# Cross-attention with top-k: batches 1 to 3 prepared among the first two groups of scores, their second key part rounded by GpSimd

## What was changed

The preparation of batch 0 stays ahead of the scores, in another order. That of batches 1 to 3 is spread over groups 0 and 1: between the evictions on VectorE, between the counts on ScalarE, between the score products on TensorE. The buffers are laid out anew so that they lie beside the scores in use. GpSimd splits the queries of batches 1 to 3, rounds their second key part, subtracts for the third, and writes their search starts. Keys are evicted once, straight to their first bf16 part, with a bias that takes the mean key out; the residual is taken from PSUM. With the mean gone from the keys, the shift of a score tile is 0.5 deviations, where it was one deviation less the mean. The diff, cut to its core:

```diff
-SHIFT = 1.0
+SHIFT = 0.5
...
 @block.sync
-            for b in range(B):
...
+            query_rows(0)
+            key_rows(0)
+            sp.wait_ge(s_pout[0], stored(0))
+            sp.wait_ge(s_cset, 1)
+            stacked(0)
+            stacked(1)
+            inputs(2)
...
+                if s <= 1:
+                    query_rows(s + 1)
+                    key_rows(s + 1)
+                if s == 0:
+                    inputs(3)
                 if s >= 1:
                     highest(s - 1)
+                if s == 1:
+                    query_rows(3)
+                    key_rows(3)
...
 @block.gpsimd
-            pool.wait_ge(s_st0, B)
+            def query_parts(b):
+
+                pool.wait_ge(s_qf, b + 1)
+                if b >= 2:
+                    pool.wait_ge(s_pout[b % 2], stored(b - 2))
+                q, (q0, q1, q2), r = qf[b % 2], qp[b % 2], qres[b % 2]
+                pool.tensor_copy(q0, q)
+                pool.drain()
+                pool.tensor_tensor(r, q, q0, ALU.subtract)
+                pool.drain()
+                pool.tensor_copy(q1, r)
+                pool.drain()
+                pool.tensor_tensor(q2, r, q1, ALU.subtract).then_inc(s_qp, 1)
+
+            def key_remainder(b):
+
+                pool.wait_ge(s_kr, b + 1)
+                pool.tensor_copy(kp[b % 2][1], kres[b])
+                pool.drain()
+                pool.tensor_tensor(kp[b % 2][2], kres[b], kp[b % 2][1], ALU.subtract).then_inc(s_kp, 1)
+
+            def search_starts(b):
+
+                pool.wait_ge(s_sg, b + 1)
...
+                pool.tensor_scalar(by_t(unit), s, SLOPE, None, ALU.mult)
...
+                pool.drain().then_inc(s_st0, 1)
+
+            query_parts(1)
+            pool.wait_ge(s_st0, 1)
 
             for s in range(1, NG):
                 g = s - 1
                 first_step(g, 0)
                 first_step(g, 1)
+                if g == 0:
+                    key_remainder(1)
+                    search_starts(1)
                 after_first(g)
                 second_step(g, 0)
+                if g == 0:
+                    query_parts(2)
                 second_step(g, 1)
                 after_second(g)
                 third_step(g, 0)
+                if g == 0:
+                    key_remainder(2)
                 third_step(g, 1)
+                if g == 0:
+                    search_starts(2)
                 highest(g)
+                if g == 0:
+                    query_parts(3)
+                    key_remainder(3)
+                    search_starts(3)
...
 @block.scalar
-                    act.activation(kf[b % 2], psf[:, 0:NK], ACT.Identity, bias=bkc[:])
-                    act.activation(kp[b % 2][0], psf[:, 0:NK], ACT.Identity, bias=bkc[:]).then_inc(s_kc, 1)
...
+            def key_first(b):
...
+                act.activation(kp[b % 2][0], ps_keys(b), ACT.Identity, bias=kbias[b % 2][:]).then_inc(s_kc, 1)
...
+            counts(0, 0, 0)
+            key_first(1)
+            input_deviation(2)
+            score_deviation(1)
+            count(0, 0, 2)
+            count(0, 0, 3)
+            input_T(2)
+            counts(0, 1, 0)
+            counts(0, 1, 1)
+            key_first(2)
+            score_deviation(2)
+            counts(0, 2, 0)
+            input_deviation(3)
+            counts(0, 2, 1)
+            input_T(3)
+            counts(0, 3, 0)
+            counts(0, 3, 1)
+
+            counts(1, 0, 0)
+            key_first(3)
+            score_deviation(3)
+            counts(1, 0, 1)
+            for r in range(1, 4):
+                counts(1, r, 0)
+                counts(1, r, 1)
...
 @block.tensor
-            pe.wait_ge(s_st0, B)
...
+            moments(1)
+            input_T(1)
+            values(1, 0, 8, s_va)
+            moments_by_k(1)
+            queries(1)
             scores(0, 0)
-
-            for s in range(NG):
+            covariance(1)
+            values(1, 8, KC, s_vb)
+            scores(0, 1)
+            spread(1)
+            variance(1)
+            keys(1)
+            scores(0, 2)
+            moments(2)
+            input_T(2)
+            scores(0, 3)
...
 @block.vector
-                    dve.tensor_tensor(kp[b % 2][2], kres, kp[b % 2][1], ALU.subtract).then_inc(s_kp, 1)
...
+            def key_residual(b):
+                dve.wait_ge(s_kc, b + 1)
+                dve.scalar_tensor_tensor(kres[b], ps_keys(b), kbias[b % 2][:], kp[b % 2][0],
+                                         ALU.add, ALU.subtract).then_inc(s_kr, 1)
...
+            evict(0, 0)
+            mask_covariance(1)
+            copy_values(1, 8, KC, s_vb, s_vbc)
+            evict(0, 1)
+            copy_spread(1)
+            copy_variance(1)
+            x_statistics(2)
+            key_residual(1)
+            evict(0, 2)
+            norm_x(2)
+            copy_moments(2)
+            evict(0, 3)
+            copy_values(2, 0, 8, s_va, s_vac)
+            copy_moments_by_k(2)
+            scale_queries(2)
+            evict(1, 0)
+            mask_covariance(2)
+            copy_values(2, 8, KC, s_vb, s_vbc)
+            evict(1, 1)
+            copy_spread(2)
+            copy_variance(2)
+            key_residual(2)
+            evict(1, 2)
+            x_statistics(3)
+            norm_x(3)
+            copy_moments(3)
+            copy_values(3, 0, 8, s_va, s_vac)
+            evict(1, 3)
...
+            key_residual(3)
```

More of the change, by code:

```diff
@@ L84, in build @@
         y = [sb(f"y{i}", [P, NK]) for i in range(2)]
-        drop = [sb(f"drop{i}", [P, NK], BF16) for i in range(G)]
+        drop_all = sb("drop", [P, G, NK + 1], BF16)
+        drop = [drop_all[:, k, 0:NK] for k in range(G)]
         signs = sb("signs", [P, G, NK], mybir.dt.int8)
@@ L136, in build, with __init__, take @@
         row1 = sb("row1", [1, P])
-        eps5, eps12 = sb("eps5", [P, 1]), sb("eps12", [P, 1])
+        eps5 = sb("eps5", [P, 1])
         ps = es.enter_context(nc.psum_tensor("ps", [P, 8, 512], F32))
         psf = ps[:].rearrange("p a b -> p (a b)")
+        class Room:
+            def __init__(self, *areas):
+                self.areas, self.used = areas, [0] * len(areas)
+            def take(self, n, dt=F32):
+                for i, area in enumerate(self.areas):
+                    if self.used[i] + n <= area.shape[1]:
+                        at = self.used[i]
+                        self.used[i] += n
+                        return area[:, at:at + n] if dt == F32 else area[:, at:at + n].bitcast(dt)
+                raise AssertionError("no room")
+        set_a = Room(arena[:, SN:SN + 2 * PN], drop_all[:].rearrange("p k n -> p (k n)").bitcast(F32))
+        set_b = Room(arena[:, 2 * G * NK:SN], heads_q[:], parts[0][:])
+        sets = [set_a, set_b]
+        wq, wk, wv, bvb, blocks = (set_a.take(D) for _ in range(5))
+        cT = [r.take(NK) for r in sets]
+        cx = [r.take(KC * (D + 1)).rearrange("p (c d) -> p c d", c=KC) for r in sets]
+        kp = [[r.take(NK // 2 + 1, BF16)[:, 0:NK] for _ in range(3)] for r in sets]
+        qres = [r.take(L) for r in sets]
+        qp = [[r.take(L // 2, BF16) for _ in range(3)] for r in sets]
+        var, sig = ([r.take(QT * H).rearrange("p (t h) -> p t h", t=QT) for r in sets] for _ in range(2))
+        stats = [r.take(QT * 6).rearrange("p (t s) -> p t s", t=QT) for r in sets]
+        agg = [r.take(QT * 2).rearrange("p (t s) -> p t s", t=QT) for r in sets]
+        rstd = [r.take(QT) for r in sets]
+        kb = [r.take(1) for r in sets]
+        xin = [r.take(QT * D).rearrange("p (t d) -> p t d", t=QT) for r in sets]
+        xnT = [r.take(L) for r in sets]
+        qf = [r.take(L) for r in sets]
+        t1, krow, nkrow = ([r.take(D) for r in sets] for _ in range(3))
+        gram = [r.take(D + 1) for r in sets]
+        xn, zq = xin, qres
+        cov = [a[:, 0:D] for a in gram]
+        kbias = [sb(f"kbias{i}", [P, 1]) for i in range(2)]
+        kres = [arena[:, G * NK:G * NK + NK]] + [cT[b % 2] for b in range(1, B)]
         used = [0]
@@ L150, in carve @@
             return a
[L152 to L180, removed]
         T = QT * P
@@ L242, in build @@
         s_w = sem("s_w")
-        s_pin = [sem(f"s_pin{i}") for i in range(2)]
+        s_pct = [sem(f"s_pct{i}") for i in range(2)]
+        s_px = [sem(f"s_px{i}") for i in range(2)]
+        s_pcx = [sem(f"s_pcx{i}") for i in range(2)]
         s_va = sem("s_va")
@@ L344, in ps_x, with ps_keys, stored @@
             return ps[:, bank_x(x), :]
+        def ps_keys(b):
+            return psf[:, 0:NK] if b == 0 else psf[:, 4 * 512:4 * 512 + NK]
+        def stored(b):
+            return 12 * 16 * (b // 2 + 1)
         def ps_bad(g):
@@ L390, in stacked @@
                     sp.wait_ge(s_x, XN * (n - HR + 1))
+                if n >= H and n % H == 0:
+                    sp.wait_ge(s_pout[n // H % 2], stored(n // H))
                 if n >= 1:
@@ new lines, in inputs, with query_rows @@
+                if b == 0:
```

(257 more changed lines are left out.)

157 lines of the change are left out of this document (41 added, 116 removed).

## The program it belongs to

```python
x = x + xattn(layernorm(x), ctx)          # below
x = x + ffn(layernorm(x))                 # 8 experts, top 1, gelu, layernorm

def xattn(q, kv):
    Q, K, V = q @ Wq.T + bq, kv @ Wk.T + bk, kv @ Wv.T + bv      # 16 heads of 8
    scores = einsum('bhqd,bhkd->bhqk', Q, K) / sqrt(8)
    top, idx = top_k(scores, 1601 // 2)
    attn = zeros_like(scores).at[idx].set(softmax(top))
    return einsum('bhqk,bhkd->bhqd', attn, V) @ Wo.T + bo
```

## The kernel as it stood

| | |
|---|---|
| median of 3 runs | 1334.73 us (1332.81 to 1337.5) |
| profiled execution | 1332.0 us, span 1330.2 us |
| VectorE (DVE) busy | 1132.0 us, 85% |
| ScalarE (ACT) busy | 1098.2 us, 83% |
| TensorE (PE) busy | 947.5 us, 71% |
| GpSimd (POOL) busy | 819.1 us, 62% |

### One profiled run, no edit

How to read it: one execution, slowest core, us unless ns; L and a number is a source line. 1 busy time by engine, 2 the same in 40 slices (tenths; PEclk the granted TensorE clock), 3 DMA queues, 4 the chain that set the end, 5 groups by cost and what they waited for, 6 DMA issues and landing times.

```text
span 1330.2 us, 22021 instructions
## 1 busy us (share of the span) xinstructions
PE 947.5 (71%) x6040; PEld 571.8 (43%) x6040; DVE 1132.0 (85%) x3239; ACT 1098.2 (83%) x1661; POOL 819.1 (62%) x2108
## 2 busy tenths in 40 slices
PE   5852276777777777777777667727776777789897
PEld 4630143344444444444444334414443444456676
DVE  3756999999999999999999999989999999977123
ACT  2328899999999999999999999959999999972310
POOL 3005767777777777777777777775666666760102
PEclk9965556655555555555555665556656666568899
DMA  5730111110111111111111111101111111300000
GB/s 140 222 125 10 17 17 18 18 18 17 18 17 17 18 17 16 14 15 16 17 20 18 17 15 17 18 8 17 18 18 17 17 17 18 71 12 9 7 0 16
DMA packets 74010, 37.35 MB, mean 28 GB/s; under 512 B 44653, under 2 KB 67202, under 8 KB 73866
## 3 DMA queue, kind: packets, MB, share of 16 engines
q1 hardware_dynamic: 73866, 35.78, 14.0%
HBM read 27.88 MB, written 7.87 MB: 27 GB/s over the span
## 4 chain that ended last, share of the span: by engine, by line
DVE 31%; ACT 30%; PE 15%; issue 11%; DVEq 7%; POOLq 3%; POOL 2%; SPq 1%; DMA 0%; ACTq 0%
ACT signs L724 24%; DVE cand L1367 8%; DVE y L1361 6%; ACT arena L735 5%; DVEq L1364 5%; DVE arena L1543 5%; PE ps L979 5%; DVE drop L1570 3%; PE ps L1085 3%; PE ps L961 2%; PE ps L964 2%; DVE cand L1382 2%; DVE top L1375 2%; PE ps L919 1%; DVE hit L1388 1%
## 5 line engine op out<-in xcount | busy, mean ns | idle before, releaser
L724 ACT ACTIVATE signs<-arena,trial 128x1601 int8<-128x1601 f32 x512 | 832.3, 1646 | 24.5 <-POOL trial L597 14.4
L961 PE MATMUL ps<-qst,kst 74*128 74x256 bf16 (+1 forms) x832 | 308.1, 379 | 182.8 <-DVE drop L1570 85.6
L964 PE MATMUL ps<-ident_b,drop 128*128 128x128 bf16 (+1 forms) x1664 | 311.5, 289 | 0.0
L1367 DVE MAX8 cand<-y 128x8 f32<-128x228 f32 (+1 forms) x896 | 279.8, 383 | 10.2
L735 ACT ACTIVATE arena<-ps 128x512 f32<-128x512 f32 (+1 forms) x448 | 225.7, 579 | 52.8 <-PE ps L964 52.1
L1543 DVE TENSOR_SCALAR_CACHE_REDUCE arena<-ps,shift 128x1601 f32<-128x1601 f32 x128 | 240.4, 1878 | 24.8 <-PE ps L1011 18.2
L1361 DVE SCALAR_TENSOR_TENSOR y<-arena,trial 128x1601 f32<-128x1601 f32 x128 | 241.2, 1884 | 7.6 <-ACT signs L724 5.2
L964 PEld LDWEIGHTS ps<-ident_b,drop 128*128 128x128 bf16 (+1 forms) x1664 | 225.8, 136 | 41.9
L542 POOL TENSOR_SCALAR trial<-sgn,nunit,base 128x1 f32<-128x1 f32 x128 | 108.1, 856 | 211.2 <-ACT signs L724 211.2
L979 PE MATMUL ps<-arena,V_all 128*9 128x256 f32 (+1 forms) x1664 | 218.2, 604 | 15.7 <-ACT arena L735 14.2
L961 PEld LDWEIGHTS ps<-qst,kst 74*128 74x128 bf16 (+1 forms) x832 | 113.1, 136 | 264.7 <-issue 120.6
(11 more groups left out here) (190 smaller groups left out, 1226.4 us busy)
## 6 DMA issues: line engine op xcount, KB each, us to landing
kst<-k_parts SPq DMA_DIRECT2D x192, 75.0 KB
k_parts<-arena SPq DMA_DIRECT2D x12, 400.2 KB, 4.2
arena<-in_ctxT SPq DMA_DIRECT2D x4, 800.5 KB
arena<-in_ctx SPq DMA_DIRECT2D x4, 768.0 KB
qst<-q_parts SPq DMA_DIRECT2D x192, 12.0 KB
q_parts<-arena SPq DMA_DIRECT2D x36, 64.0 KB, 1.6
qst<-tops SPq DMA_DIRECT2D x128, 0.5 KB
V_all<-in_W SPq DMA_DIRECT2D x1, 1536.0 KB
```

The source lines that it names most:

```text
L724: act.activation(signs[:, k, :], S_at(g, k), ACT.Sign, bias=trial[:, col(t)], scale=-1.0, accum_out=sgn[r % 2][:, col(t)]).then_inc(s_cnt[ ...
L961: pe.matmul(ps_x(x)[0:m, q:q + L], kst[0:3 * PART + 2, n % HR, c * P:c * P + m], qst[0:3 * PART + 2, n % HR, :], start=True, stop=False)
L964: mm = pe.matmul(ps_x(x)[0:m, q + t * P:q + t * P + P], drop[h * QT + t][:, c * P:c * P + m], ident_b[:], start=False, stop=(t == QT - 1))
L1367: dve.max(cand[:, k, 8 * i:8 * i + 8], y[k % 2][:, i * SEG:e])
```

## Expected

VectorE and ScalarE together were taken to bound the steady groups. Scores starting 46 us earlier, with most given back to preparation inside groups 0 and 1, left some 10 us: 1324 us, range 1303 to 1339.

## Measured

Change in run time: -1.3%.

The changed kernel takes 1317.76 us as the median of 4 runs (1314.28 to 1319.59), the kernel before 1333.77 us beside it: a ratio of 0.9873, with an interval of 0.9843 to 0.9903. It is 16 us faster.

A forecast was written before the change was run, and what follows sets the result against it.

The forecast's parts named there:

- an earlier start: At the beginning: group 0's scores start near 42 us instead of 88.28, 46 us earlier, of which some 10 us are left.
- most of the lead was given back: In groups 0 and 1: preparation of batches 1 to 3 between evictions and counts leaves some 10 of 46 us.
- The step that failed: Group 1: three rounds of counts behind the last key remainder lead to its first candidate pass near 141 us, before near 151.
- The costs on GpSimd: Per batch, key remainder about 5.5 us with drains, query split about 2.5, search starts 1.5; three of each some 28 us.
- The stretching named as the risk: GpSimd's wide instructions stretch by half again beside VectorE's, 14 us more, kernel 1340 us; chance of slower by over 0.3%: 0.18.

## Afterwards

### Why the time was forecast rightly and its cause was not

The prediction was 1324 us, faster by 10 us, out of an earlier start. The kernel got faster by 16 us, and the time lies in the range, but the main cause is another one. That the time came out in the range is in part luck.

- **The main cause is a repair that the kernel before runs and the changed one does not.** Where several scores of a row equal its threshold, VectorE takes a branch that drops those beyond the 800th score kept. In the kernel before, one row of group 21 has such a tie, and VectorE spends about 871 to 891 us on the loop that looks for the row and on the repair; that group's step is 52.87 us where others take 33 to 34. With the repair alone left out, the kernel before fell from 1337.10 to 1323.85 us, 13 us. With one repair forced into the changed kernel, its ratio to the kernel before went from 0.9873 to 0.9946, 10 us. So 10 to 13 of the 16 us are the repair. The prediction never asked whether a data-dependent branch was taken; the scan that numbers the equal scores was in the trace before, once, at 882.02 us.
- **The tie fell away with the new arithmetic of the keys, the shift, or both.** The change also takes the mean out of the keys, goes another way to their parts, and halves the shift. With the shift alone halved, the kernel before stayed at 1.0018 with its repair; the changed kernel with the full shift got two repairs in other groups and took 1355.16 us. Which scores come out equal depends on these and on the inputs. That the new order of the work has no part in it is argued from the edit; no run changes the order alone.
- **The start is worth about 5 to 7 us.** With a repair in both kernels the changed one is at 0.9946, 7 us; with none in either it is 0.9963 by the two ratios, 5 us, each uncertain by some 5 us. At the first candidate pass of group 4 the traces have a lead of 5.2 us. The mechanism was there (the first count came at 42.61 us in place of 91.95), and most of the lead was given back, as forecast.
- **The step that failed is the one from GpSimd to the candidate passes.** The prediction had group 1's pass wait for three rounds of counts behind the last key remainder, near 141 us in place of 151. It came at 148.48 us against 151.08 before. The counts came late too: GpSimd reached group 1's first step at 126.5 us in place of 122, and the fourth count of the pass's tile ended at 146.3 us. But they were not what held the pass. In VectorE's order group 0's pass stands behind batch 3's key residual (115.42 us); it ran at 117.68 us, and from there VectorE was busy for 29.82 of the next 30.80 us. With GpSimd's 5.9 us of wide work for batch 3 taken out, group 1's second round of counts moved by 6.3 us and its pass by 2.2.
- **Part of what held VectorE was the order of GpSimd's work, and not its sum.** VectorE waited 8.28 us, until 79 us, for batch 2's split queries, which GpSimd made behind batch 1's key remainder. With the two exchanged, and the same work, both passes came 3.9 us sooner and the kernel took 1310.16 us, 0.9816. The larger wait stayed: between 42.6 and 117.7 us VectorE stood for 18.5 us, in three waits, ahead of the key residuals for ScalarE's first key part, and ScalarE for 24.3 us for TensorE's key product. No run takes that chain apart.
- **The costs on GpSimd held, one of them not by its own working.** A remainder was forecast at 5.5 us with its drains; its instructions took 1.52 + 3.02 us twice and 1.52 + 4.41 us once. The forecast 3.6 us for the subtraction does not follow by columns, as 0.72 us for 256 columns gives 4.5 us for 1601. The Trainium skill says of such instructions in "GPSIMD Engine Reference", section 4.1, that one input runs roughly at line rate and two inputs about half as fast as on VectorE. The trace fits the first, 1.52 us where ScalarE's rounding of a tile of that size took 1.54; for two inputs it shows 3.02 us where VectorE's subtraction took 1.83, a factor of 1.65.
- **The stretching named as the risk did occur, where GpSimd's work for batch 3 met VectorE's first candidate passes.** Beside the first pass the subtraction took 4.41 in place of 3.02 us, and the pass 2.90 us in place of the 1.81 us it took with the remainder left out. "GPSIMD Engine Reference" of the Trainium skill names in section 8 the shared SBUF interfaces, with contention where the VectorE instruction has two SBUF inputs; this pass is one, and the trace agrees. It cost group 1's pass 1 to 2 us, not 14.

### What to carry to other kernels

When two traces differ, put the same marker of each group side by side over the whole span before crediting the part that was edited: here the start gave 5 us by group 4, and one group at 861 us gave 18. Look in the trace before for branches that depend on the data, and count how often they ran; a change in rounding can switch them on or off, and a time won so is won for these inputs. When preparation is spread among the work of a busy queue, order each helper engine's work by which result the busy queue meets first.

### What the runs showed that was not expected

A stop of 19 us on VectorE cost 13 us by the run that left it out and 10 us by the run that put it in, while two such stops cost 19 us each in the changed kernel with the full shift. Why one stop cost less than its length stays open. In the kernel before, from 895 to 1130 us, TensorE's granted clock was 0.59 behind the stop and 0.50 with the repair left out, TensorE was busy for 169.30 and 181.01 us, and a group took 33.3 and 34.1 us. But the clock also differs between executions where no stop is near: from 200 to 320 us it was 0.51 in the changed kernel and 0.62 in the one with the forced repair, which comes only at 874 us. And behind that repair nothing was made good: from the first pass of group 23 to that of group 31 the changed kernel took 279.2 us with it (911.64 to 1190.85) and 279.2 us without it (896.56 to 1175.74).

Passing over a tile that needs no repair is not free either: ahead of the repair of group 21, entering the branch and looping over the tiles up to the tied one, which only loads and compares, left VectorE idle for 5.10 us in the kernel before.
